# One embedding feature by one-hot products for three tiles instead of two, moved between tile 0's products and its layers, and the last products in two pieces

**Profiler page.** One profiled execution on the slowest core, in us unless ns is written; L12 is line 12 of the kernel. 1 busy time (PEld: TensorE's weight loads), 2 busy tenths in 40 slices (PEclk: granted clock), 3 DMA queues, 4 the chain that ended last, 5 costly groups with the idle time before them and its releaser, 6 DMA issues.

```text
span 103.2 us, 3420 instructions
## 1 busy us (share of the span) xinstructions
PE 92.0 (89%) x1507; PEld 76.0 (74%) x1507; DVE 57.2 (55%) x111; ACT 50.1 (49%) x82; POOL 67.5 (65%) x77
## 2 busy tenths in 40 slices
PE   0499959989999999999985899999999999988992
PEld 0117818868888889888874789988989899844970
DVE  5588989989989989906057239011108211107311
ACT  4389899599549838094252103170333223224030
POOL 6577877777778778777777777777777777400000
PEclk9999999999999999999999999999999999999999
DMA  1599999999999998422222222112222222200000
GB/s 32 192 244 251 232 221 218 241 221 224 227 267 257 226 229 198 134 52 59 60 51 57 57 51 57 51 51 56 52 65 57 65 54 56 52 6 0 0 6 1
DMA packets 5024, 11.95 MB, mean 116 GB/s; under 512 B 1939, under 2 KB 2067, under 8 KB 5009
## 3 DMA queue, kind: packets, MB, share of 16 engines
q1 hardware_dynamic: 2879, 7.38, 29.0%
q0 software_dynamic: 2112, 4.33, 17.8%
q10 hardware_dynamic: 18, 0.02, 0.1%
HBM read 11.72 MB, written 0.00 MB: 114 GB/s over the span
## 4 chain that ended last, share of the span: by engine, by line
PE 76%; DMA 9%; ACT 5%; issue 3%; DVE 2%; SPq 2%
PE xps L724 10%; PE xps L725 9%; PE mps L848 8%; PE mps L870 8%; PE xps L768 7%; DMA table<-tbl 7%; PE xps L805 6%; PE gps L805 6%; PE gps L724 6%; PE gps L725 5%; PE mps L844 3%; PE gps L860 3%; DMA gidx<-gather_ids 2%; ACT xt L418 1%; PE xps L747 1%
## 5 line engine op out<-in xcount | busy, mean ns | idle before, releaser
L378 POOL DMA_INDIRECT rows<-sixteen_tables,row_of x64 | 63.8, 998 | 19.5 <-issue 18.6
L590 DVE TENSOR_SCALAR onehot<-ids_sb,row_id 125x1024 fp32r<-125x1024 int16 (+1 forms) x40 | 25.9, 708 | 1.5 <-ACT ids_sb L389 1.5
L724 PE MATMUL xps<-onehot,table_hi 125*128 125x512 f32 (+1 forms) x48 | 17.2, 367 | 1.2 <-ACT ids_sb L389 1.2
L725 PE MATMUL xps<-onehot,table_lo 125*128 125x512 f32 (+1 forms) x48 | 16.5, 354 | 0.0
L655 DVE TENSOR_SCALAR h<-mps,b_sb 128x128 f32<-128x128 f32 x10 | 3.5, 349 | 21.2 <-PE mps L848 12.7
L418 ACT COPY xt<-xps 128x512 f32<-128x512 f32 (+2 forms) x17 | 9.4, 567 | 10.9 <-PE xps L768 10.9
L575 DVE TENSOR_TENSOR table_lo<-table,mps 125x1024 fp32r<-125x1024 f32 (+1 forms) x9 | 10.4, 1156 | 1.7 <-ACT mps L409 1.7
L724 PEld LDWEIGHTS xps<-onehot,table_hi 125*128 125x128 f32 x48 | 9.0, 188 | 3.0 <-ACT ids_sb L389 1.7
L724 PE MATMUL gps<-onehot,table_hi 125*128 125x512 f32 (+1 forms) x32 | 10.7, 351 | 0.3 <-issue 0.3
L409 ACT CAST mps<-table 125x1024 fp32r<-125x1024 f32 (+1 forms) x9 | 8.8, 978 | 4.3 <-DVE table_lo L575 4.3
L848 PE MATMUL mps<-pairs_t,wp 117*128 117x128 f32 x72 | 10.2, 278 | 0.5 <-DVE pairs_t L644 0.4
(11 more groups left out here) (83 smaller groups left out, 120.7 us busy)
## 6 DMA issues: line engine op xcount, KB each, us to landing
table<-tbl SPq DMA_DIRECT2D x8, 480.0 KB
rows<-sixteen_tables,row_of POOLq DMA_INDIRECT x64, 6.4
wp<-w_pairs SPq DMA_DIRECT2D x1, 702.0 KB
table<-tbl SPq DMA_DIRECT2D x1, 600.0 KB
wd<-w_dense SPq DMA_DIRECT2D x1, 512.0 KB, 9.7
w_sb<-w SPq DMA_DIRECT2D x1, 512.0 KB
table<-tbl SPq DMA_DIRECT2D x2, 240.0 KB
dense_t<-dense SPq DMA_DIRECT2D x1, 256.0 KB, 9.1
```

Of the source, the lines that this page charges most:

```text
L378: nc.gpsimd.indirect_dma_start(rows[:, c % ROWS_RING, :], None, sixteen_tables, bass.IndirectOffsetOnAxis(ap=row_of[:, c:c + 1], axis=0),) ...
L590: nc.vector.tensor_scalar(onehot[:, step % ONEHOT_RING, 0:width], ids_of(u), row_id[:, k:k + 1], None, ALU.is_equal).then_inc(onehot_dve, 1)
L724: nc.tensor.matmul(o, table_hi[:, r, k, :], ids, start=(k == 0 and (x == 0 or u < LAST_UNIT)), stop=False)
L725: last = nc.tensor.matmul(o, table_lo[:, r, k, :], ids, start=False, stop=(k == ROWS_PER_PART - 1 and (x > 0 or u < LAST_UNIT)))
```

**Old kernel.**

- time, median of 3 runs: 105.05 us (104.55 to 105.22)
- profiled execution: 105.06 us, span 103.2 us
- granted TensorE clock: 1.00 of full speed
- TensorE busy: 92.0 us (89%), 1507 matmuls
- VectorE busy: 57.2 us (55%)
- ScalarE busy: 50.1 us (49%)
- GpSimd busy: 67.5 us (65%)
- 44 to 103 us of the span: TensorE busy: 53.9 of 59 us
- chain that ended last: TensorE 76%, DMA 9%, ScalarE 5%, issue 3%, VectorE 2%

**Task.**

```python
e = stack([tbl_f[ids[:, f]] for f in range(26)], axis=1)        # 512 x 26 x 128
combined = concatenate([dense[:, None, :], e], axis=1)          # 512 x 27 x 128
inter = einsum('bfd,bgd->bfg', combined, combined)[:, iu, ju]   # upper triangle: 351
h = concatenate([dense, inter, dense], axis=1)
h = maximum(h @ W_top1 + b_top1, 0)
h = maximum(h @ W_top2 + b_top2, 0)
y = h @ W_top3
```

**Change tried.** The single feature is now made by one-hot products for tiles 1, 2 and 3 (LATE_TILES is 3), and is gathered for tile 0 alone. The ten late steps move from behind tile 0's first layer to between tile 0's products and its first layer; tile 1's products move behind them, between the pieces of that layer. The late comparisons begin earlier, the first four ahead of VectorE's split of the late table, each waiting by a new semaphore for the steps of "rest" whose one-hot columns it overwrites. Tile 1's products no longer wait for the copy of "rest". Tile 3's last products are made in two pieces, the first of three chunks and the second of one.

```diff
-LATE_TILES, LATE_PER_PART = 2, 10
+LATE_TILES, LATE_PER_PART = 3, 10
...
-STAGES = [("rest", 0), ("rest", 1), ("part", 0, 0), ("rest", 2), ("part", 0, 1), ("group", 4), ("rest", 3),
-          ("rest", 4), ("part", 0, 2), ("rest", 5), ("group", 5), ("rest", 6), ("part", 0, 3), ("rest", 7), ("z", 0),
-          ("group", 6), ("part", 1, 0), ("group", 7), ("late ids", 0, 6), ("part", 1, 1), ("pairs", 0), ("hidden1", 0, 0), ("part", 1, 2), ("hidden1", 0, 1), ("late ids", 6, 10),
-          ("part", 1, 3), ("z", 1), ("hidden1", 0, 2), ("hidden1", 0, 3),
-          ("late", 0), ("late", 1), ("late", 2), ("late", 3), ("late", 4), ("hidden2", 0, 0),
-          ("late", 5), ("late", 6), ("late", 7), ("late", 8), ("late", 9), ("hidden2", 0, 1), ("group", 8),
+STAGES = [("rest", 0), ("rest", 1), ("rest", 2), ("part", 0, 0), ("rest", 3), ("part", 0, 1), ("group", 4), ("rest", 4),
+          ("part", 0, 2), ("rest", 5), ("group", 5), ("rest", 6), ("part", 0, 3), ("rest", 7), ("late ids", 4, 10), ("z", 0),
+          ("late", 0), ("late", 1), ("late", 2), ("late", 3), ("late", 4), ("group", 6), ("late", 5), ("late", 6),
+          ("pairs", 0), ("late", 7), ("late", 8), ("late", 9), ("hidden1", 0, 0), ("group", 7), ("part", 1, 0),
+          ("hidden1", 0, 1), ("part", 1, 1), ("hidden1", 0, 2), ("part", 1, 2), ("hidden1", 0, 3), ("part", 1, 3), ("z", 1),
+          ("hidden2", 0, 0), ("group", 8), ("hidden2", 0, 1),
           ("pairs", 1), ("group", 9),
...
-          ("last group", 15, 1), ("part", 3, 3), ("z", 3), ("output", 2),
+          ("last group", 15, 1), ("last part", 3, 0), ("last part", 3, 1), ("z", 3), ("output", 2),
...
+            def late_comparisons(first, end):
+                for k in range(first, end):
+                    dve.wait_ge(rest_done, ((k + 1) * LATE_TILES * P - 1) // (2 * BATCH) + 1)
+                    nc.vector.tensor_scalar(late_hot[:, k], late_ids[0:ROW_PARTS], late_row_id[:, k:k + 1], None,
+                                            ALU.is_equal).then_inc(late_onehot, 1)
+
             dve.wait_ge(iota_made, 3)
             nc.vector.tensor_copy(late_row_id[:], late_row_id_i[:]).then_inc(late_rows_ready, 1)
+            dve.wait_ge(late_rows_ready, 1)
+            dve.wait_ge(late_ids_loaded, 16)
+            late_comparisons(0, 4)
...
-                if k == ROWS_PER_PART - 1:
+                if k < ROWS_PER_PART - 1:
+                    last.then_inc(rest_done, 1)
+                else:
...
-            def part_interactions(t, g):
-                pe.wait_ge(xps_copied, max(chunk_item(t * CHUNKS_PER_TILE + (g + 1) * CHUNKS_PER_GROUP - 1),
-                                           REST_ITEM if t else UNITS_ITEM[LAST_UNIT]) + 1)
+            def part_interactions(t, g, first, end):
+                item = chunk_item(t * CHUNKS_PER_TILE + g * CHUNKS_PER_GROUP + end - 1)
+                pe.wait_ge(xps_copied, max(item, UNITS_ITEM[LAST_UNIT], REST_ITEM if t >= 2 else 0,
+                                           LATE_ITEM if t >= SINGLE_TILES else 0) + 1)
...
-                for q in range(g * Q_PER_GROUP, (g + 1) * Q_PER_GROUP):
+                for q in range(g * Q_PER_GROUP + 2 * first, g * Q_PER_GROUP + 2 * end):
...
-                    part_interactions(t, n[0])
+                    part_interactions(t, n[0], 0, CHUNKS_PER_GROUP)
+                elif stage == "last part":
+                    piece = (0, CHUNKS_PER_GROUP - 1, CHUNKS_PER_GROUP)
+                    part_interactions(t, GROUPS_PER_TILE - 1, piece[n[0]], piece[n[0] + 1])
```

More of the change, by code:

```diff
@@ L225, in build @@
         late_high, late_low, late_onehot = sem("late_high"), sem("late_low"), sem("late_onehot")
+        rest_done = sem("rest_done")
         gathered = {i: sem(f"gathered{i}") for i, item in enumerate(XPS_ITEMS) if item[0] == "group"}
@@ L604, in _ @@
                     "p (k d) -> p k d", d=DIM), ALU.subtract).then_inc(late_low, 1)
[L606 to L613, removed]
             def interactions(t):
@@ L806, in part_interactions @@
                                                 start=True, stop=True)
-                if g == GROUPS_PER_TILE - 1:
+                if (g + 1, end) == (GROUPS_PER_TILE, CHUNKS_PER_GROUP):
                     last.then_inc(gps_filled, 1)
```

**Effect.** The kernel now needs 0.82% less time.

The changed kernel takes 103.91 us (median of 20 runs, 103.12 to 104.94), the kernel before 104.97 us beside it (20 runs, 103.82 to 107.63). The ratio is 0.9918, with a 95% interval of 0.9892 to 0.9945: faster by 0.8%. The profiled execution took 103.63 us, with a span of 101.8 us where that of before had 103.2.

The account below looks back on a forecast made before the run. From 44 us on TensorE sets the end, busy for 53.9 of the last 59 us. Terms: +1.2 - 0.1 - 0.8 - 0.6 - 0.45 + 0.2 = -0.55, and about 0.3 us more from smaller waits: 104.2 us, range 103.1 to 105.3.

Parts of the forecast that it names:

- Twenty late passes over 384 columns: Late steps on TensorE: 384 columns in place of 256, about 0.06 us more per pass, 1.2 us over twenty passes.
- One transposition and one gather of the single feature: One 128-column transposition and one gather go, about 0.1 us on TensorE; the gathers were not what it waited for.
- Two plain waits: Around tile 0 on TensorE: gaps of 0.28 and 0.43 us should go, with start-up around them 0.8 us.
- Half of the 1.24 us issue gap: Gap around tile 0 without releaser: half counted, 0.6 us, as other instructions come there but perhaps not a better feed.
- the sentence on how the kernel might get slower: Issue gap stays whole elsewhere and tile 1's pairs make TensorE wait a microsecond: 105.7 us.
- The last products in two pieces: At the end, 24 of the last 32 products no longer wait for the last chunk's copy: about 0.45 us gained.
- VectorE's longer comparisons: Ten longer comparisons fall into 3.7 us that VectorE sat idle before tile 0's transposition, and cost nothing.
- A new wait of 0.2 us before tile 1's pairs: Behind tile 1's products, hidden2 and a group cover the way to its pairs tightly; 0.2 us allowed for a wait.
- 0.3 us from smaller waits ahead: Smaller waits ahead of the first products of tile 0 and of tile 1's hidden layer: about 0.3 us gained.

**Why the prediction was right, and which of its steps were not.**

The forecast was 104.2 us with a range of 103.1 to 105.3; measured were 103.91 us against 104.97 us (0.9918, interval 0.9892 to 0.9945). The changed kernel is faster because TensorE, which sets the end, was relieved of more waiting than it was given work. In the traces the late steps cost 1.1 us more and later gaps 0.5 to 0.8 us more; against that stand the idle gap in tile 1's products (1.24 us in one trace of the kernel before and 0.36 in another, 0.14 in the changed kernel), two plain waits (0.94 us together, from start to start), 0.36 us at the end, and 0.3 to 0.4 us ahead of the last pass of "rest". The gap, in the second part of tile 1's products, comes from instructions that arrive late. Two runs show it, with one trace each: when nothing was done to the kernel before but to put 28 tiny products at its very start, so that all its instructions moved by 56 passes, that gap was gone and the kernel took 103.8 us against 104.7 us (0.994, interval 0.9906 to 0.9973). When one stage of the changed kernel was swapped so that TensorE reached the same place of its stream sooner, a gap of 0.54 us came back there and the ratio to the kernel before rose to 0.998 (0.9943 to 1.0022, which still touches the interval of the changed kernel); in that trace another late gap was 0.2 us longer too, and one of 0.38 us was absent.

That the total came out is in part luck: the forecast counted 0.6 us for the gap, which was worth 0.2 to 1.1, nothing for the 0.5 to 0.8 us that later gaps took back, and 0.2 us for a wait that didn't come.

The four stretches of the path, in both traces of the kernel before and in the one of the changed kernel (us):

```
                                              before   before, 2nd   changed
start to the last pass of "rest"               52.37      52.44       52.04
to tile 1's first product of pairs, hidden1    16.99      16.06       15.79
to the last transposition of a chunk           22.69      22.40       23.16
to the end of the span                         11.15      11.20       10.81
span                                           103.2      102.1       101.8
```

- **Twenty late passes over 384 columns cost 1.2 us more.** Right: they stand 0.17 to 0.18 us apart against 0.12. With the third tile's columns taken out again that stretch of the changed kernel was 1.12 us shorter (4.05 against 5.17).
- **One transposition and one gather of the single feature go, 0.1 us.** They went: the traces have one such transposition in place of two, and 76 instructions on GpSimd in place of 77. What it gave was not measured apart.
- **Two plain waits, 0.28 us on the copy of "rest" and 0.43 us on tile 0's pairs, go, with start-up 0.8 us.** Right, and a little more: neither is in the trace of the changed kernel. From the start of the pass ahead to the start of the one that waited was 0.55 and 0.70 us before and is 0.20 and 0.11 us, 0.94 us less together. What stands there in TensorE's and VectorE's lists matters: with tile 1's products merely spread over tile 0's layer, and the late steps and their comparisons left behind, the wait on the pairs grew to 1.38 us and the time stayed that of the kernel before (1.001, interval 0.997 to 1.0049). Some 1.0 us of that wait was VectorE at the late comparisons, which the change had moved ahead of tile 0's transposition.
- **Half of the 1.24 us issue gap goes, because perhaps the feed is no better.** The step failed in its reason, and its size was luck. I took 1.24 us for the gap's size, and it was one draw: a second trace of the same kernel had 0.36 us there. And the new order doesn't feed TensorE better, it puts slower instructions (a piece of tile 0's layer between two parts) where TensorE waits for the next block of instructions: the block landed when TensorE was at pass 570, with 27 to go, where in the first trace of before it already stood at the gap. What is left there is 0.14 us.
- **Gaps elsewhere.** Only the sentence on how the kernel might get slower had them, as the whole gap moved. The sum put them at nothing. In fact smaller ones appeared at two later places, 0.30 us at TensorE's 1103rd pass and 0.38 us at its 1354th. They are the reason why the third stretch of the table became 0.5 to 0.8 us longer, though its stages are the same. I missed this.
- **The last products in two pieces gain 0.45 us.** Right in mechanism, a little too large: 0.36 us. With them in one piece again the way from the last transposition to VectorE's was 1.47 us, as before, and 1.11 us with two. My estimate took 48 of 64 passes as moved off the path; with their start tied to the end of a transposition that itself takes 0.3 us, somewhat less was.
- **VectorE's longer comparisons cost nothing.** Right: they ran from 44.6 to 46.0 us and from 49.0 to 51.1 us, and the first late pass stood right behind "rest" at 52.16 us.
- **A new wait of 0.2 us before tile 1's pairs.** There was none: their transposition at 66.52 us follows hidden2 without an idle time.
- **0.3 us from smaller waits ahead.** The last pass of "rest" is indeed 0.33 to 0.40 us earlier; 0.14 us of the 0.33 stood already at the first pass of "rest" (43.92 before, 43.78 after), but that is a difference between executions: the second trace of before has 43.79 there, and all of its 0.40 us lies within "rest". That was not taken apart.

How much of the 0.8% comes from the block's gap and how much from the plain waits and the last pieces is not settled: by the traces the gap alone is 0.2 to 1.1 us, as it fell out in one execution or the other.

**What to carry to other kernels.**

A gap in a run of equal small instructions that has no releaser is worth a count: if it comes back at the same number of instructions in another kernel or another run, it belongs to the instruction stream, and the stage in which it stands is innocent. Then compare two versions only after asking what each puts around those places; a reordering may owe its gain to that, and may lose it with the next edit ahead of it. A gap's length in one trace is one draw: it was 1.24 us in one execution and 0.36 in another, so take a second trace before you put a size on it. And look at what every engine has in its list where you move a stage: moving tile 1's products apart, with VectorE's comparisons left ahead of a copy, traded 1.24 us of late instructions for 0.95 us more of waiting on that copy.

**What the runs showed of the hardware that I had not expected.**

The instruction queue brings 16,384-byte packets, 12 in every run, 0.88 to 1.51 us each. Seventeen gaps of 0.13 us or more, with no releaser, stand behind TensorE's first 100 passes in eight of the nine traces. At each TensorE went on between 1.25 and 1.54 us after such a packet had landed, always at about the same passes (345, 597 to 600, 725, 1103, 1354; some 126 passes apart or a multiple). The ninth trace, of the kernel with 56 passes put at its start, has none. For the gap at the 600th pass the transfer began at pass 501 or 502 in the changed order, and at pass 538 in one trace of the kernel before and 471 in the other; what sets its start is not shown. The small products pass at about 0.011 us each, so 100 of them take 1.1 us, and a packet is not there yet.

The Trainium skill, page "Runtime: NRT & Kernel Launch", section "Instruction fetch mechanics", says that the instruction memory is refilled in blocks of 16 KiB, 256 instructions. The packets of these traces have that size, and 126 passes, each with its weight load, come to 252 instructions. The section also calls the cost of crossing a block's end mostly hidden. At many of these crossings it is; where small products run it often is not: 0.14 to 1.24 us for one crossing.

Work without any use can pay: 56 passes that took 2.8 us at the start, most of it while TensorE had nothing to do, made the kernel 0.6% faster (ratio 0.994).
